# GpSimd issues gathers in a block of 40, stores only behind them, and normalises in place

## The diff under test

GpSimd issues gathers 0 to 39 without waiting for TensorE, on 16 semaphores in place of 4. It then goes through blocks in pairs: the deviation of a pair, followed by three gathers until all 64 are out, and from then on by up to three stores. The last six blocks get single deviations, and VectorE finishes their mean and variance in the step of their statistics. The normalised rows are written over `rows_all` in place of the ring `res`, so VectorE no longer waits for a store, and the four empty steps at the end go.

```diff
+    LANDINGS = 16
+    SINGLES = BLOCKS - 6
+    FIRST_GATHERS = 40
...
-        LAST2 = BLOCKS - 1 + DONE_LAG + 4
+        LAST2 = BLOCKS - 1 + DONE_LAG
...
             def gather(n):
-                if n.number >= 4:
-                    pool.wait_ge(turned, n.number - 3)
+                wait(pool, gathered[n % LANDINGS], n // LANDINGS * 16)
                 pool.sem_inc(pool_turns)
                 pool.indirect_dma_start(
...
-                    .then_inc(gathered[n.slot], 16)
+                    .then_inc(gathered[n % LANDINGS], 16)
...
+            def deviation2(f, n):
+                pool.wait_ge(mv2_ready, f + n)
+                wait(pool, res_ready, f + n - 4)
+                slot = f % 4
+                pool.tensor_tensor(var2[:, slot:slot + n], mv2[:, slot:slot + n, 1], eps_col[:, 0:n], ALU.add)\
+                    .then_inc(var2_ready, n)
+                pool.wait_ge(var2_ready, f + n)
+                pool.tensor_tensor(rstd2[:, slot:slot + n, 0], var2[:, slot:slot + n], minus_half[:, 0:n], ALU.pow)\
+                    .then_inc(rstd2_ready, n)
...
-                    out=out_rows, in_=res[:, f.slot, :], in_offset=None,
+                    out=out_rows, in_=rows_all[:, f, 0:D], in_offset=None,
...
-            def step2(m):
-                if (m + 4).valid(BLOCKS):
-                    gather(m + 4)
-                if (m - DONE_LAG - 4).valid(BLOCKS):
-                    scatter_out(m - DONE_LAG - 4)
-                f = m - DONE_LAG - 1
-                if f.half == 1 and f.valid(BLOCKS):
-                    deviation2(f)
...
-            for n in range(4):
-                gather(At(0, n))
-            every_step(0, LAST2, step2)
+            for n in range(FIRST_GATHERS):
+                gather(n)
+            fetched, sent = FIRST_GATHERS, 0
+            for f in range(0, SINGLES, 2):
+                deviation2(f, 2)
+                if fetched < BLOCKS:
+                    for n in range(fetched, min(fetched + 3, BLOCKS)):
+                        gather(n)
+                    fetched = min(fetched + 3, BLOCKS)
+                else:
+                    for n in range(sent, min(sent + 3, f)):
+                        scatter_out(n)
+                    sent = min(sent + 3, f)
+            for f in range(SINGLES, BLOCKS):
+                deviation2(f, 1)
+                for n in range(sent, f):
+                    scatter_out(n)
+                sent = f
+            scatter_out(BLOCKS - 1)
...
             def finish(f):
-                ve.wait_ge(rstd2_ready, (f + 1).number)
-                wait(ve, stored[f.slot], f.turn * 16)
-                ve.tensor_scalar(res[:, f.slot, :], done_rows(f, D), mv2[:, f.slot, 0:1], rstd2[:, f.slot, :],
+                ve.wait_ge(rstd2_ready, f + 1)
+                ve.tensor_scalar(rows_all[:, f, 0:D], rows_all[:, f, 0:D], mv2[:, f % 4, 0:1], rstd2[:, f % 4, :],
...
             def aggregate2(f):
-                ve.bn_aggr(mv2[:, f.slot, :], stats2[:, f.half, :]).then_inc(mv2_ready, 1)
+                ve.wait_ge(stats2_ready, f + 1)
+                ve.bn_aggr(mv2[:, f % 4, :], stats2[:, f % 2, :]).then_inc(mv2_ready, 1)
...
+                n = f.number
+                if 0 <= n < SINGLES:
+                    statistics2(n)
+                    if n >= 3:
+                        finish(n - 3)
+                    if n >= 1:
+                        aggregate2(n - 1)
+                elif n >= SINGLES:
+                    statistics2(n)
+                    for late in tail_finishes[n - SINGLES]:
+                        finish(late)
+                    if n == SINGLES:
+                        aggregate2(n - 1)
+                    aggregate2(n)
+                    if n == BLOCKS - 1:
+                        finish(n)
+
+            tail_finishes = [[SINGLES - 3], [SINGLES - 2, SINGLES - 1], [SINGLES], [SINGLES + 1],
+                             [SINGLES + 2, SINGLES + 3], [SINGLES + 4]]
```

More of the change, by code:

```diff
@@ L163, in attention_moe @@
         var = sb("var", [P, C])
+        var2 = sb("var2", [P, 4])
         zeros = sb("zeros", [P, PAIRS])
@@ L250, in attention_moe @@
         rstd2 = sb("rstd2", [P, 4, 1])
-        res = sb("res", [P, 4, D])
         token = sb("token", [P, BLOCKS], U32)
@@ L337, in attention_moe @@
         items_known = sem("items_known")
-        gathered = sems("gathered", 4)
+        gathered = sems("gathered", LANDINGS)
         turned = sem("turned")
@@ L495, in gather @@
             def gather(n):
-                if n.number >= 4:
-                    pool.wait_ge(turned, n.number - 3)
+                wait(pool, gathered[n % LANDINGS], n // LANDINGS * 16)
                 pool.sem_inc(pool_turns)
                 pool.indirect_dma_start(
-                    out=rows_all[:, n.number, :], out_offset=None, in_=rows_dram,
-                    in_offset=bass.IndirectOffsetOnAxis(ap=token[:, n.number:n.number + 1], axis=0))\
-                    .then_inc(gathered[n.slot], 16)
@@ L506, in deviation2 @@
[L506 to L513, removed]
+                    out=rows_all[:, n, :], out_offset=None, in_=rows_dram,
@@ new lines, in gather @@
+                    in_offset=bass.IndirectOffsetOnAxis(ap=token[:, n:n + 1], axis=0))\
+                    .then_inc(gathered[n % LANDINGS], 16)
[8 more added lines that the diff above has]
+                    .then_inc(rstd2_ready, n)
@@ L515, in scatter_out @@
             def scatter_out(f):
-                pool.wait_ge(res_ready, (f + 1).number)
+                pool.wait_ge(res_ready, f + 1)
                 pool.sem_inc(pool_turns)
                 pool.indirect_dma_start(
-                    out=out_rows, in_=res[:, f.slot, :], in_offset=None,
-                    out_offset=bass.IndirectOffsetOnAxis(ap=token[:, f.number:f.number + 1], axis=0))\
-                    .then_inc(stored[f.slot], 16)
-            def step2(m):
-                if (m + 4).valid(BLOCKS):
-                    gather(m + 4)
-                if (m - DONE_LAG - 4).valid(BLOCKS):
-                    scatter_out(m - DONE_LAG - 4)
-                f = m - DONE_LAG - 1
-                if f.half == 1 and f.valid(BLOCKS):
-                    deviation2(f)
@@ L533, in _ @@
-            pool.wait_ge(token_ready, 1)
-            for n in range(4):
-                gather(At(0, n))
-            every_step(0, LAST2, step2)
+                    out=out_rows, in_=rows_all[:, f, 0:D], in_offset=None,
+                    out_offset=bass.IndirectOffsetOnAxis(ap=token[:, f:f + 1], axis=0))\
+                    .then_inc(stored[f % 4], 16)
+            pool.wait_ge(token_ready, 1)
+            for n in range(FIRST_GATHERS):
+                gather(n)
+            fetched, sent = FIRST_GATHERS, 0
@@ L780, in turn_block @@
             def turn_block(n):
-                pe.wait_ge(gathered[n.slot], 16 * (n.turn + 1))
+                pe.wait_ge(gathered[n.number % LANDINGS], 16 * (n.number // LANDINGS + 1))
                 pe.transpose(blkT_ps[n.half][:, 0:P], rows_all[:, n.number, 0:D], ident[:]).then_inc(turned, 1)
@@ L1094, in statistics2 @@
             def statistics2(f):
-                ve.bn_stats(stats2[:, f.half, :], done_rows(f, D)).then_inc(stats2_ready, 1)
+                ve.bn_stats(stats2[:, f % 2, :], rows_all[:, f, 0:D]).then_inc(stats2_ready, 1)
             def finish(f):
-                ve.wait_ge(rstd2_ready, (f + 1).number)
-                wait(ve, stored[f.slot], f.turn * 16)
-                ve.tensor_scalar(res[:, f.slot, :], done_rows(f, D), mv2[:, f.slot, 0:1], rstd2[:, f.slot, :],
+                ve.wait_ge(rstd2_ready, f + 1)
+                ve.tensor_scalar(rows_all[:, f, 0:D], rows_all[:, f, 0:D], mv2[:, f % 4, 0:1], rstd2[:, f % 4, :],
                                  ALU.subtract, ALU.mult).then_inc(res_ready, 1)
             def aggregate2(f):
-                ve.bn_aggr(mv2[:, f.slot, :], stats2[:, f.half, :]).then_inc(mv2_ready, 1)
+                ve.wait_ge(stats2_ready, f + 1)
+                ve.bn_aggr(mv2[:, f % 4, :], stats2[:, f % 2, :]).then_inc(mv2_ready, 1)
             items = [ve.alloc_register(f"item{k}_{what}") for k in range(4) for what in ("column", "score")]
```

## The computation

```python
x = _layernorm(x + attention(x, W_qkv))
scores = softmax(x @ gate_w.T); top_scores, sel = top_k(scores, 2)
# for each of a token's two experts e, with its score s:
#   out[token] += s * ((silu(x @ w1[e]) * (x @ w3[e])) @ w2[e])
x = _layernorm(x + out)
```

## Baseline

| what | value |
| --- | --- |
| time, median of 3 | 436.79 us (436.32 to 437.52) |
| profiled execution: own time / span | 435.94 / 434.2 us |
| PE, DVE, ACT, POOL busy | 86%, 70%, 60%, 58% of the span |
| POOL busy in 270 to 300, 300 to 330, 330 to 360 us | 23.80, 23.76, 23.75 of 30 us |
| PE busy in the same stretches | 28.00, 28.28, 28.45 of 30 us |
| granted TensorE clock from 205 to 420 us | 1.00 |
| chain that ended last | PE 57%, POOL 16%, issue 11%, DVE 9% |

### One profiled run, no edit

One profiled execution on the slowest core, in us unless ns is written; L12 is line 12 of the kernel. 1 busy time (PEld: TensorE's weight loads), 2 busy tenths in 40 slices (PEclk: granted clock), 3 DMA queues, 4 the chain that ended last, 5 costly groups with the idle time before them and its releaser, 6 DMA issues.

```text
span 434.2 us, 11118 instructions
## 1 busy us (share of the span) xinstructions
PE 373.6 (86%) x3031; PEld 356.2 (82%) x3031; DVE 303.0 (70%) x1336; ACT 258.8 (60%) x774; POOL 249.9 (58%) x500
## 2 busy tenths in 40 slices
PE   5998999999999503449999999999999999999980
PEld 4898999999999402339999999999999998999970
DVE  2498989999999769954555667666666666667770
ACT  2666776777767312236677666666666666666630
POOL 2134655556455557753333377778877787755554
PEclk9999999999999855559999999999999999999995
DMA  2345221222211110011110011111111111100000
GB/s 67 117 129 160 62 74 51 74 63 62 74 51 52 39 39 0 2 39 29 26 26 22 22 39 45 45 46 47 45 51 41 44 45 52 40 26 26 26 25 30
DMA packets 26122, 21.18 MB, mean 49 GB/s; under 512 B 3160, under 2 KB 24032, under 8 KB 26080
## 3 DMA queue, kind: packets, MB, share of 16 engines
q1 hardware_dynamic: 21984, 12.00, 9.5%
q0 software_dynamic: 4096, 8.66, 7.4%
HBM read 12.00 MB, written 8.65 MB: 48 GB/s over the span
## 4 chain that ended last, share of the span: by engine, by line
PE 57%; POOL 16%; issue 11%; DVE 9%; DMA 3%; ACT 1%; SPq 0%; POOLq 0%; DVEq 0%; ACTq 0%
PE bank L793 19%; PE bank L802 9%; POOL out_dram L519 7%; PE bank L709 7%; PE bank L685 6%; PE bank L673 3%; PE bank L701 3%; PE bank L675 3%; POOL rows_all L501 3%; DVE blkhot L1028 2%; POOL rstd L512 2%; DMA rows_all<-rows,token 2%; PE bank L729 2%; DVE rowhot L1031 2%; PE bank L668 2%
## 5 line engine op out<-in xcount | busy, mean ns | idle before, releaser
L793 PE MATMUL bank<-xT_all,w_now 128*128 x1248 | 167.0, 278 | 0.8 <-ACT w_now L621 0.8
L793 PEld LDWEIGHTS bank<-xT_all,w_now 128*128 128x128 f32 x1248 | 153.7, 194 | 1.1 <-issue 1.1
L616 ACT ACTIVATE act<-bank 128x256 f32<-128x256 f32 x156 | 59.8, 383 | 77.6 <-PE bank L793 77.6
L1075 DVE TENSOR_TENSOR gated<-act,bank 128x256 f32<-128x256 f32 x156 | 64.9, 416 | 55.5 <-ACT act L616 50.8
L621 ACT ACTIVATE w_now<-w 128x512 f32 x156 | 97.0, 623 | 0.0
L802 PE MATMUL bank<-w2s,gated 128*128 x624 | 95.5, 276 | 0.1
L501 POOL DMA_INDIRECT rows_all<-rows,token x64 | 63.1, 986 | 44.0 <-PE bank L783 26.6
L802 PEld LDWEIGHTS bank<-w2s,gated 128*128 128x128 f32 x624 | 82.0, 192 | 0.3 <-issue 0.3
L519 POOL DMA_INDIRECT out_dram<-res,token x64 | 63.8, 997 | 25.6 <-issue 18.3
L1084 DVE SCALAR_TENSOR_TENSOR rows_all<-bank,rows_all 128x128 f32 x156 | 54.0, 346 | 27.7 <-issue 14.4
L433 POOL TENSOR_TENSOR var<-mv,eps_col 128x2 f32<-128x2 f32 x32 | 6.2, 194 | 67.9 <-DVE mv L948 67.9
(11 more groups left out here) (138 smaller groups left out, 633.0 us busy)
## 6 DMA issues: line engine op xcount, KB each, us to landing
rows<-x SPq DMA_DIRECT2D x32, 136.0 KB, 1.9
xin<-in_L_attn_x_dram SPq DMA_DIRECT2D x32, 128.0 KB, 2.2
w<-in_L_ffn_w_dram SPq DMA_DIRECT2D x2, 1024.0 KB, 5.7
w2s<-in_L_ffn_w_dram SPq DMA_DIRECT2D x2, 512.0 KB, 4.9
rows_all<-rows,token POOLq DMA_INDIRECT x64, 2.6
out_dram<-res,token POOLq DMA_INDIRECT x64, 2.3
w_in<-in_L_attn_W_qkv_dram SPq DMA_DIRECT2D x1, 192.0 KB
gate_in<-in_L_ffn_gate_w_dram SPq DMA_DIRECT2D x1, 4.0 KB
```

The source lines that it names most:

```text
L616: act.activation(act1[:, k], h_ps[k][:, 0:HC * P], ACT.Silu).then_inc(act_ready, 1)
L793: ins = pe.matmul(h_ps[k][:, c * P:(c + 1) * P], w_now[:, slot, c * P:(c + 1) * P], xT_flat[:, bass.ds(column, P)], start=True, stop=True)
L1075: ve.tensor_tensor(gated[:, 2 * m.half + k], act1[:, k], h_ps[k][:, HC * P:2 * HC * P], ALU.mult)\
```

## Timing with the edit

New time over old: 0.984, so faster.

The kernel went from 436.56 us (median of 4) to 429.69 us (median of 4, 429.32 to 429.84): ratio 0.984, 95% interval 0.982 to 0.986, or 6.9 us less. The forecast was 424.2 us, 12.4 us less than 436.56. The profiled execution took 429.77 us, with a span of 427.8 us where it was 434.2 us.

A forecast was written before the change was run, and what follows sets the result against it. The prediction took GpSimd to bound the kernel from about 250 to 375 us. From 436.8 us it took 10.6 for the expert stage and 2 for the end, giving 424.2 us, range 422.3 to 428.5.

The forecast's parts named there:

- The main step: Expert stage: one DMA fewer per pair takes GpSimd from 6.18 to 4.89 us, under TensorE's 5.58; the stretch loses 10.6 us.
- The other candidate: Expert stage: VectorE's wait for the landed store bounds it; without it, several us less, up to 10; no chance given.
- The moved gathers: Before the first deviation: forty gathers at 0.94 + 0.30 us fill idle GpSimd time, some 50 us, ending near 237 us.
- The step that failed: Kernel's end: the landing behind the last store's issue stays as it was, so no change was counted there.
- The tail's 2 us: Last add to last store's issue: with single deviations an estimated 4.5 us in place of 6.5, 2 us less.

## Looking back

### Why the prediction was wrong

**The main step was right: GpSimd bound the expert stage, and one DMA fewer in a pair frees it.** The prediction had a pair fall from 6.18 us to TensorE's 5.58 us and the stage lose 10.6 us. In the changed kernel a pair takes 5.57 us, TensorE has no gap from 270 to 365 us (95.00 us busy of 95, against 89.73), and it is through with its work 10.2 us earlier (410.6 against 420.8 us of the span); the 41 intervals of its transposes lost 125.0 - 114.4 = 10.6 us, and in that execution they began 0.5 us later. This is the main cause of the gain. The other candidate, VectorE's wait for a landed store, was taken away alone in the kernel before: 436.38 against 436.35 us, nothing. Nor are the 16 landing semaphores the cause: on them alone the kernel before kept 125.1 us for the 41 intervals, and the changed kernel on 4 kept 114.4. That leaves GpSimd's order. It was not tried alone, and as written it could not be: no store is issued before the ninth pair's deviation, and a ring of four results has no room for a fifth until the first is stored.

**The moved gathers went into GpSimd's idle time, as forecast, and cost no more each than before:** 0.94 us and 0.30 us of issue, and all were out 8.2 us before the first deviation was wanted. Forty in a row are also never many at once: a gather landed 2.5 us after its issue (median) and one was issued every 1.25 us, so two or three were under way.

**The step that failed is the sentence that what follows the last store stays as it was.** It counted the end from the last store's issue and held the 5.3 us behind it (428.96 us to the end at 434.2) to be a landing that does not change. It is a landing, which did stay (2.5 us from the issue to the start of the DRAIN in both kernels), and then GpSimd's closing DRAIN, and that went from 2.53 to 6.53 us. That is 4.0 of the 5.5 us by which the forecast was off. The new order and the stores' own semaphores made it together. With the same order of DMAs, but the stores signalling the gathers' 16 semaphores in place of four of their own, the drain was 2.53 us again and the kernel took 425.38 us. With the old order and 16 landing semaphores in place of 4 the drain was 4.49 us and the kernel 1.96 us slower than before.

What the drain counts was worked out from the drains of ten kernels, all within 0.01 us of a whole number of units of 0.0817 us. In the eight kernels whose stores have semaphores of their own, its length in units is the number of DMAs from GpSimd's first one whose semaphore no later DMA of its own signalled. In the kernel before, gathers and stores alternated almost to the end: the last 4 gathers, the 3 stores among them and the 24 stores behind make 31. Moving all gathers ahead left all 64 stores behind the last 16 gathers: 80. With 32 landing semaphores in the kernel before, the rule gave 87 units, 7.10 us, before the run; measured were 7.099. With two stores left out of the changed kernel it gave two units less, and measured were 6.364 us in place of 6.527. It fails where gathers and stores share semaphores: 31 and 19 units are left for 16 and 4 semaphores, 15 more each than it says. Where the 15 come from, and what GpSimd does in a unit, was not shown.

The DRAINs at the start of these ten kernels took 7 to 10 ns on four engines and 169 or 171 ns on GpSimd. The closing ones took 123 or 124 ns on SyncE, 412 to 416 ns on ScalarE, 602 or 603 ns on TensorE, 384 to 643 ns on VectorE and 1.5 to 7.8 us on GpSimd.

**The tail's 2 us were mis-sized.** The prediction counted only from the last add to the last store and took the add to come as early as TensorE. That part was even shorter than said (3.9 us, not 4.5). But GpSimd, with single deviations and two stores behind the first of them, had fallen behind, VectorE, in order, waited 1.61 us for a deviation, and the last add came only 7.9 us earlier where TensorE came 10.2. The last store was issued 10.4 us earlier in all (7.9 us behind TensorE's end, where it was 8.2), so the tail gave 0.2 us and not 2. With the two stores left out, that distance fell from 7.9 to 6.9 us, so their backlog is about 1.0 us of it. The rest lies in the line of the last deviations and stores, of which no other order was tried.

In the spans: 10.4 us earlier at the last store, 4.0 us more in the drain, 6.4 us in all; by the medians it is 6.9 us.

### What to carry to other kernels

Where one engine issues in order what another waits for, count its issues per step, not its busy share: moving one of GpSimd's four DMAs out of every pair of steps was worth 10 us, although GpSimd was busy for only four fifths of the time. When DMAs move on GpSimd's queue, look at its closing drain as well as at its last DMA: while the stores had semaphores of their own it cost 0.08 us for each of GpSimd's DMAs, counted from the first one whose semaphore no later DMA signalled, and letting the stores signal the gathers' semaphores gave 4 us back. In the two runs that shared semaphores each store waited for the DMA before it on its semaphore, and GpSimd's deviations kept their pace of 5.58 us a pair.

### What the runs showed of the hardware that was not expected

The closing DRAIN of GpSimd is no constant: 1.55 to 7.83 us over ten kernels, equal to the nanosecond (2526) for three of them, always within 0.01 us of a whole number of units of 0.0817 us, although it stands behind the program's own waits for the landing of every store. It went into the time in full (1.96 us more of drain, 1.96 us more of time, in the kernel before with 16 landing semaphores). The rise of the granted clock at the start of the expert stage, from 0.50 to 1.00, came at somewhat different times between executions (0.80 to 0.95 as the mean from 195 to 205 us). Between the runs with 0.80 and 0.90 TensorE's end was 1.0 us apart, which is as large as some of the effects looked for here.
